# Layer border of a three-layer graph-attention kernel: later s_i dots for the second half, s_j columns on ScalarE, and a near tile between the score transposes

### What is the reference?

```python
for l in range(attn_w.shape[0]):
    si = x @ attn_w[l, :d]
    sj = x @ attn_w[l, d:]
    scores = si[:, :, None] + sj[:, None, :] + attn_b[l]
    scores = jnp.where(scores >= 0, scores, 0.2 * scores)
    scores = jnp.where(mask, scores, -jnp.inf)
    attn = jax.nn.softmax(scores, axis=-1)
    agg = jnp.einsum('bij,bjd->bid', attn, x)
    h = layernorm(x + agg, g1[l], beta1[l])
    ff = jax.nn.gelu(h @ W1[l] + b1[l], approximate=False) @ W2[l] + b2[l]
    x = layernorm(h + ff, g2[l], beta2[l])
```

### What does the change do?

At the border, four things change. The dot product for s_i of the tiles of half B leaves `second_stats` and comes behind `guard(A)` as `late_dots`, taken from the normalised `h`; its column `c8` is made just ahead of `guard(B)`. The two scaled s_j columns of half B (`s8`, `s2`) are made by ScalarE (`far_columns`) and no longer by VectorE. TensorE transposes the scores of tiles 4 and 5, aggregates near tile 1, and then transposes those of tiles 6 and 7. GpSimd masks tiles 1 and 2 earlier and applies the affine of the B tiles later.

```diff
@@ GpSimd, layers 0 and 1, half B @@
-                        for do, r in ((power, 0), (mask, 0), (power, 1), (affine, 0), (power, 2), (mask, 1), (power, 3), (mask, 2),
-                                      (affine, 1), (affine, 2), (mask, 3), (affine, 3)):
+                        for do, r in ((power, 0), (mask, 0), (power, 1), (mask, 1), (power, 2), (power, 3), (mask, 2), (affine, 0),
+                                      (affine, 1), (mask, 3), (affine, 2), (affine, 3)):
@@ VectorE @@
+            def late_scores(l):
+
+                a, b = UR, NT
+                need(steps[0])
+                dve.scalar_tensor_tensor(c8[:, a:b], s_ij[:, a:b, 0], attn_bias[:, l:l + 1], rise_row[:, a:b], ALU.add, ALU.mult)\
+                    .then_inc(cols_ready, 1)
...
                 if l + 1 < L:
-                    reduce(h[:, t], attn_row[:, l + 1, 0], ALU.mult, ALU.add, 0.0, s_raw[:, t, 0:1])
+                    w = 0 if half == 0 else 1
+                    if half == 0:
+                        reduce(h[:, t], attn_row[:, l + 1, 0], ALU.mult, ALU.add, 0.0, s_raw[:, t, 0:1])
                     need(steps[0])
-                    step(dve.scalar_tensor_tensor(s_mid[:, t], neg_sum[:, l + 1], mv[:, 1, t, 0:1], s_raw[:, t], ALU.mult, ALU.add))
+                    dve.wait_ge(var_ready[1], u * UR + r + 1)
+                    step(dve.scalar_tensor_tensor(s_mid[:, t, w:2], neg_sum[:, l + 1, w:2], mv[:, 1, t, 0:1], s_raw[:, t, w:2],
+                                                  ALU.mult, ALU.add))
+
+            def late_dots(l):
+
+                for r in range(UR):
+                    dve.wait_ge(z_ready, (l * HALVES - 1) * UR + r + 1)
+                    reduce(h[:, UR + r], attn_row[:, l, 0], ALU.mult, ALU.add, 0.0, s_ij[:, UR + r, 0:1])
...
-                    dve.scalar_tensor_tensor(s_ij[:, t], s_mid[:, t], rstd[:, 1, t:t + 1], zero_row[:, 0:2], ALU.mult, ALU.add)\
-                        .then_inc(s_ready, 1)
+                    dve.scalar_tensor_tensor(s_ij[:, t, half:2], s_mid[:, t, half:2], rstd[:, 1, t:t + 1], zero_row[:, half:2],
+                                             ALU.mult, ALU.add).then_inc(s_ready, 1)
...
                     guard(A)
                     scores(A, UR - 1)
+                    late_dots(l)
                     row_max(l, 1, UR)
                     scores(A, UR)
...
+                    late_scores(l)
                     guard(B)
                     scores(A, UR + 3)
...
                 if l + 1 < L:
                     second_shift(B, UR - 1)
-                    columns(l + 1, 1)
@@ ScalarE, first thing in layers 1 and 2 @@
+            def far_columns(l):
+
+                act.wait_ge(s_ready, (l + 1) * NT)
+                act.activation(s2[:, UR:NT], s_ij[:, UR:NT, 1], ACT.Copy, scale=SLOPE).then_inc(far_cols_ready, 1)
+                act.activation(s8[:, UR:NT], s_ij[:, UR:NT, 1], ACT.Copy, scale=1.0 - SLOPE).then_inc(far_cols_ready, 1)
...
                 if l:
+                    far_columns(l)
                     make_factor(l)
@@ TensorE @@
                     if l and t == 0:
-                        s_rows(l, 1)
+                        s_rows(l, 1, 0, 2)
+                    if l and t == 1:
+                        s_rows(l, 1, 2, UR)
```

More of the change, by code:

```diff
@@ L176, in adj_ffn_kernel @@
         cols_ready = sem("cols_ready")
+        far_cols_ready = sem("far_cols_ready")
         guard_ready = sem("guard_ready")
@@ L528, in scores @@
                     dve.wait_ge(h_copied, u + 1)
-                    dve.wait_ge(cols_ready, (l + 1) * HALVES if u else 1)
+                    dve.wait_ge(cols_ready, u + 1 if u else 1)
+                    if l:
+                        dve.wait_ge(far_cols_ready, 2 * l)
                 if u == 0 and t == UR:
@@ L935, in exps @@
                 by_dve = t in DVE_MASKS[u]
+                if u >= HALVES and u % HALVES == 0 and t == UR:
+                    act.wait_ge(far_cols_ready, u)
                 act.wait_ge(dve_masked if by_dve else masked, masks_before(u, t, by_dve))
@@ L1132, in turn_neighbours, with s_rows @@
                 ins.then_inc(nbrt_done, 1)
-            def s_rows(l, half):
-                for r in range(UR):
+            def s_rows(l, half, a=0, b=UR):
+                for r in range(a, b):
                     t = half * UR + r
@@ L1139, in s_rows @@
                     ins = pe.transpose(s_bank[half][:, r * P:(r + 1) * P], s_ij[:, t, 1:2].to_broadcast([P, P]), ident[:])
-                ins.then_inc(s_done, 1)
+                if b == UR:
+                    ins.then_inc(s_done, 1)
             def broadcast(u):
```

### What does the profiler show before the change?

One profiled execution on the slowest core, in us unless ns is written; L12 is line 12 of the kernel. 1 busy time (PEld: TensorE's weight loads), 2 busy tenths in 40 slices (PEclk: granted clock), 3 DMA queues, 4 the chain that ended last, 5 costly groups with the idle time before them and its releaser, 6 DMA issues. The chain is left out here.

```text
span 369.1 us, 5306 instructions; the slowest of 8 cores (361.6 to 369.1 us)
## 1 busy us (share of the span) xinstructions
PE 312.0 (85%) x1776; PEld 217.7 (59%) x1776; DVE 280.2 (76%) x766; ACT 215.1 (58%) x346; POOL 198.6 (54%) x299
## 2 busy tenths in 40 slices
PE   0255699989989688999979968899897899999996
PEld 0244588637648576764844857676383486354485
DVE  2888598897989988978697998896755957945521
ACT  1295559678475337679555533768834854854742
POOL 1370777288605756749860575677998744700000
PEclk9976699999999889999998988999999999999999
DMA  7899700221110000012311000300150000000101
GB/s 135 265 274 245 245 0 2 77 98 56 57 58 2 0 0 3 0 59 63 110 58 58 2 0 0 115 2 0 59 170 2 1 2 1 1 2 0 57 2 57
DMA packets 12843, 21.54 MB, mean 58 GB/s; under 512 B 1424, under 2 KB 9744, under 8 KB 12688
## 3 DMA queue, kind: packets, MB, share of 16 engines
q1 hardware_dynamic: 12816, 21.21, 19.4%
HBM read 20.15 MB, written 1.05 MB: 57 GB/s over the span
## 5 line engine op out<-in xcount | busy, mean ns | idle before, releaser
L1187 PE MATMUL agg<-X,prob 128*128 128x257 f32 x288 | 75.8, 419 | 4.0 <-ACT prob L937 3.8
L1187 PEld LDWEIGHTS agg<-X,prob 128*128 128x128 f32 x288 | 59.0, 212 | 16.6 <-ACT prob L937 7.5
L1251 PE MATMUL ff<-w2s,prob 128*128 128x256 f16 x576 | 65.0, 273 | 0.6 <-DVE prob L587 0.6
L1251 PEld LDWEIGHTS ff<-w2s,prob 128*128 128x128 f16 x576 | 56.0, 98 | 8.6 <-DVE prob L587 1.5
L324 POOL TENSOR_TENSOR prob<-prob,nbr_t 128x512 f32<-128x512 f32 x40 | 49.3, 1254 | 18.2 <-DVE prob L532 18.2
L1227 PE MATMUL work<-inT,w1s 128*128 128x512 f16 x192 | 47.6, 388 | 10.0 <-DVE prob L587 8.1
L937 ACT ACTIVATE prob<-prob,s 128x512 f32<-128x512 f32 x48 | 33.6, 716 | 30.7 <-POOL prob L324 28.2
L892 ACT ACTIVATE h<-h,shift,rstd 128x256 f32<-128x256 f32 x48 | 27.5, 595 | 40.6 <-DVE shift L456 40.4
L307 POOL TENSOR_TENSOR var_e<-mv,eps_row 128x1 f32<-128x1 f32 (+1 forms) x66 | 16.6, 251 | 57.6 <-DVE mv L572 21.1
L1227 PE MATMUL agg<-inT,w1s 128*128 128x512 f16 x192 | 44.5, 381 | 1.0 <-DVE prob L587 1.0
L308 POOL TENSOR_TENSOR rstd<-var_e,neg_half 128x1 f32<-128x1 f32 (+1 forms) x66 | 38.3, 580 | 5.2
(11 more groups left out here) (138 smaller groups left out, 561.7 us busy)
## 6 DMA issues: line engine op xcount, KB each, us to landing
chunk<-in_w SPq DMA_DIRECT2D x20, 512.0 KB, 3.7
prob<-in_adj SPq DMA_DIRECT2D x8, 512.0 KB, 11.4
row_s<-in_rows SPq DMA_DIRECT2D x1, 1536.0 KB, 21.3
X<-in_x SPq DMA_DIRECT2D x2, 512.0 KB, 7.7
nbr<-in_x SPq DMA_DIRECT2D x1, 1024.0 KB, 5.2
attn_row<-in_attn_rows SPq DMA_DIRECT2D x1, 512.0 KB, 5.5
out<-nbr_t SPq DMA_DIRECT2D x2, 256.0 KB, 2.2
out<-nbr_t SPq DMA_DIRECT2D x4, 128.0 KB, 1.9
```

The lines of the kernel that those rows point to most:

```text
L1187: ins = pe.matmul(sum_bank[half][r][:, 0:D + 1], prob[:, 1 - half, t, r * P:(r + 1) * P], X[:, t, :], start=(t == 0 or bool(near) and t == ...
L1251: ins = pe.matmul(ff[r % 2][:, 0:D], hid[:, k, i, r * P:(r + 1) * P], w2s[:, slot, j, k], start=(k == 0 and i + j == 0), stop=(k == KH - 1 ...
```

### How long did it take before?

| what | us |
|---|---|
| median of 3 runs (lowest, highest) | 370.59 (369.72, 371.37) |
| the profiled execution's own time | 370.89 |
| its span on core 3, the slowest | 369.1 |
| PE busy in the span | 312.0 (85%) |
| DVE busy in the span | 280.2 (76%) |
| ACT busy in the span | 215.1 (58%) |
| POOL busy in the span | 198.6 (54%) |

### Faster or slower?

The kernel now needs 0.68% more time.

The changed kernel is slower: a median of 373.3 us against 370.7 us, a ratio of 1.0068 with a 95% interval of 1.0049 to 1.0088, or about 2.5 us. The prediction was 367.6 us, faster by 3 us.

What follows compares the result with a forecast made beforehand. Each layer border was taken as bound by a chain through VectorE, held up at its end by TensorE. A gain of 1.7 us a border, 3.4 us for two, less 0.4 us, gave 367.6 us, range 365.4 to 370.0 us.

Steps and rivals of the forecast that it cites:

- TensorE would no longer hold up the broadcast: Layer border: with tile 1 aggregated before the last s_j, about half of 6.51 us moves, so H's broadcast waits for the guard alone.
- The guard would come 1.7 to 2.3 us earlier: First guard at each border: earlier by 1.7 to 2.3 us, as column operations and four dots leave the stretch before it.
- the 0.3 to 0.8 us counted for them: Four dots of 0.39 us leaving the stretch before the first guard: only 0.3 to 0.8 us together, as they partly hid GpSimd's rstd.
- The three column operations: VectorE, last s_j to row maxima: their removal frees 218.73 to about 220.43, 1.09 us of it in a drawn-out first one.
- The dots would be paid back at 0.35 us each, 1.4 us in all: VectorE between first guard and far scores: the four moved dots cost about 0.35 us each, 1.4 us a border.
- 0.4 us would cover what collides anew with GpSimd: Taken off the 3.4 us gain of two borders: 0.4 us for new collisions with GpSimd or later losses.
- VectorE's idle 1.45 us: VectorE's wait before the first far score: 1.45 us a border, expected to vanish and make up much of the gain.
- the forecast gain: Each layer border: 1.7 us, the first far score at about 225.0 instead of 226.70; two borders give 3.4 us.
- What is gained at a border would be kept to the end: Behind each border: VectorE is nearly full there, so the 1.7 us gained should be kept.
- The way to a slower kernel that was named beforehand: Each border: guard gains nothing, late dots fully delay far scores and second guard, 1.4 us less small savings; about 372.8 us.

### Why was the prediction wrong?

**The main cause.** Moving four dot products behind the first guard cost about 3.3 us of VectorE's time at each of the two layer borders, not the 1.4 us that was forecast, because they now run beside GpSimd's mask and affine. With these dots put back in their old place and the rest of the change kept, the kernel took 0.9923 of the time before the change (95% interval 0.9894 to 0.9951), against 1.0068 for the full change: a difference of 1.4%, 5.4 us, and of sign.

**TensorE would no longer hold up the broadcast: right on 13 of 16 borders (8 cores, two each).** With near tile 1 between the score transposes, the broadcast of H began 0.21 to 0.22 us behind the start of H there; before the change it was 0.20 to 1.73 us. On the other three it still began 0.85 to 1.12 us behind: the 8 matmuls that are left took 3.43 to 3.69 us at a mean granted clock of 0.54 to 0.56, against 2.00 us at 1.00 on the thirteen. In the changed kernel the moved dots hide this delay. Without dots in that place it shows: VectorE waited 0.61 to 1.64 us for the broadcast on five borders with the dots left out and on seven with them put back.

**The guard would come 1.7 to 2.3 us earlier: right in size, otherwise in its parts.** It came 1.91 us earlier at both borders, measured from the first near score. The moved dots gave 0.43 us of it (with the dots put back 1.48 us were left), within the 0.3 to 0.8 us counted for them: as forecast, they had mostly filled the wait for GpSimd's rstd. The three column operations were counted with 1.7 us. The stretch from the last s_j to the row maxima shrank by 0.76 us only, from 1.94 to 1.18 us, because the delay beside GpSimd's mask passed to the instruction ahead (1.12 us for a single column). The last s_j itself came 1.16 us earlier, of which the dots explain 0.43 us. The forecast's own terms (1.7 us, and 0.3 to 0.8 us) add up to 2.0 to 2.5 us, so the hit within 1.7 to 2.3 us is in part luck.

**The dots would be paid back at 0.35 us each, 1.4 us in all, and 0.4 us would cover what collides anew with GpSimd: wrong, and this step turned the sign.** The dots occupied 3.28 us, with durations of 0.41, 1.37, 0.94 and 0.84 us. The price was taken from dots that ran while GpSimd was idle or busy with one-column instructions. Read from PSUM in one operand, at the same place and with GpSimd busy, the four took 1.67 us by their durations; with both operands in SBUF but at a time when GpSimd was idle, 1.72 us; in the changed kernel it was 3.57 us. So it takes two SBUF operands and a GpSimd instruction at once. The extra 1.9 us a border are 3.8 us in all, and the kernel whose dots read PSUM ran in 0.9964 of the time before the change, 1.0% or 3.8 us below the changed one.

The trace before the change already held a sign of this. On every core and at both borders one dot of the same shape, for s_j, took 0.74 us, and the next one 0.38 us. On core 3 the long one ended 0.28 us behind an addition of GpSimd. Its rows at the second border, VectorE and then GpSimd:

```profile
213.53 0.74 DVE L443 CUSTOM_DVE_ANT_0 junk<-h,attn_row 128x256 bf16<-128x256 f32 x1
...
214.30 0.38 DVE L443 CUSTOM_DVE_ANT_0 junk<-h,attn_row 128x256 bf16<-128x256 f32 x1
```

```profile
213.26 0.73 POOL L342 TENSOR_TENSOR X<-X,row_s 128x256 f32<-128x256 f32 x1
```

The Trainium skill states this rule, in "SBUF — State Buffer", section "Who interferes with whom": "A DVE instruction with two SBUF inputs contends with a GpSimd instruction that reads SBUF". The section calls the ports that the two engines share an exclusive lock, and says that the order of issue decides which of them blocks. The trace agrees: the three long dots ended 0.27 to 0.29 us behind the end of a GpSimd instruction that had started before them. The same section says that a VectorE instruction with at most one SBUF input, outside the two-port modes, does not contend; the PSUM dots, 0.42 us beside a running mask, agree with that.

**VectorE's idle 1.45 us was counted as a gain at each border: wrong, and it would have about halved the forecast gain even without the long dots.** The timeline read was that of the slowest core, core 3. Of the 16 borders only four had this wait, with 2.76 to 2.86 us between the last near and the first far score; the other twelve had 1.53 to 1.58 us. The wait goes with the granted clock: on the four, the 16 matmuls of near tiles 1 and 2 took 6.41 to 6.51 us at a mean clock of 0.55 to 0.56, on the twelve 4.90 to 5.33 us at 0.68 to 0.74. Core 2 in the kernel before, at the second border:

```profile
217.61 0.74 DVE L532 SCALAR_TENSOR_TENSOR prob<-work,s,hT_rest 128x512 f32<-128x512 f32 x1
218.28 0.74 DVE L443 CUSTOM_DVE_ANT_0 junk<-work,nbr,u_half 128x512 bf16<-128x512 f32 x1
...
219.18 0.75 DVE L532 SCALAR_TENSOR_TENSOR prob<-ff,s,hT_rest 128x512 f32<-128x512 f32 x1 [0.16 <-issue]
```

There is almost nothing to win from the wait there. The slowest core had it at both borders, but cores 4 and 1, only 1.8 and 1.9 us faster in the span, at neither. With dots at full speed the balance on such a core is 1.91 us earlier and 2.70 - 1.55 = 1.15 us longer, 0.76 us a border and not 1.7 us. The kernel with the PSUM dots is in line with that: it gained 0.36% (95% interval 0.09 to 0.63%), or 1.3 us for both borders.

**What is gained at a border would be kept to the end: right for the loss, only in part for a gain.** Behind the first border the mean lag of the changed kernel stayed at 1.09 us from the first score of half B until the last feed-forward sum of half A was added, 46 us later. With the PSUM dots, though, the first far score came 0.89 and 1.22 us earlier than before the change, counted from the first near score, and the first score of half B only 0.26 and 0.71 us. Why 0.5 to 0.6 us go there was not tried.

**The way to a slower kernel that was named beforehand** gave 372.8 us, near the measured 373.3 us, but by another mechanism: there the guard gained nothing and the dots cost their ordinary 1.4 us. The guard gained 1.91 us and the dots cost 3.3 us. That the two numbers are close is chance.

**What stays open.** The borders explain 1.96 us of the measured 2.5 us. In the profiled executions the mean core of the changed kernel also lost 0.7 us in each of two feed-forward stretches whose instructions are the same. In the second, from 277 to 296 us, the granted clock was lower on more cores: 0.82 on three cores and 0.91 on two after, 0.91 on two before. Core 3 in that stretch, before and then after (busy us and instruction counts of PE, PEld, DVE, ACT and POOL, then the clock):

```profile
277.00:296.00 19.00, 15.20 (x89) 8.16 (x87) 15.01 (x43) 11.71 (x21) 14.53 (x34) 1.00 0.00 1
```

```profile
277.00:296.00 19.00, 16.05 (x84) 8.72 (x83) 14.55 (x40) 12.44 (x23) 11.79 (x27) 0.82 0.00 0
```

At the lower clock TensorE was busy for longer with fewer matmuls. One execution of each kernel cannot tell whether the change brings this or the moment at which the clock falls. Which of the parts that stay (columns on ScalarE, tile 1 between the transposes, the mask order) brings how much of the 1.48 us was not tried either.

### What carries over to other kernels?

Before an instruction is moved, look at what the other engines do at its new time, not only at whether its own engine has room: on VectorE a dot with two SBUF operands took 1.37 us beside GpSimd instead of 0.42 us, so put such an operation where GpSimd waits, or feed one operand from PSUM. Compare the durations of the same instruction and shape in the trace before the change: one that is longer than its like (0.74 against 0.38 us here) names the price. Read an idle time on every core before counting it as a gain; here it stood at 4 of 16 borders, those with the lowest clock. And ask what the moved work cost in its old place: here it hid under another wait, so that there was only 0.43 us to win.

### What did the runs show of the hardware?

- The same dot of 128x256 f32 took 0.42 us while GpSimd was idle and 1.37 us beside a mask of GpSimd. The blocked time is shown as duration and not as idle time: the view of waits has nothing of it, and the busy time of VectorE on the slowest core rose from 280.2 to 282.5 us with four instructions fewer.
- GpSimd paid as well: its multiplication took 0.91 us beside the dots with two SBUF operands and 0.73 us beside those that read PSUM, its mask 1.26 and 1.16 us.
- Very small instructions are hit as hard: at the end of the second norm an instruction on one column took 1.12 us, while GpSimd's mask of 1.17 us ran. The same instruction with no mask beside it took 0.15 us. Both rows are from the kernel after, VectorE first:

```profile
219.08 1.12 DVE L457 SCALAR_TENSOR_TENSOR shift<-mv,rstd 128x1 f32<-128x1 f32 x1
```

```profile
219.01 1.17 POOL L325 TENSOR_TENSOR prob<-prob,nbr_t 128x512 f32<-128x512 f32 x1 [0.17 <-DVE prob L542]
```

In the kernel before, the same mask had fallen on the first of the column operations (1.09 us). Handing those to ScalarE thus did not do away with this delay, it passed it to the instruction ahead. With the dots put back, the last s_j and its shift started just before the mask (215.91 and 216.04 us, the mask at 216.07 us), and both stayed short (0.21 and 0.15 us).
